# Row maxima through TensorE transposes in a quantised feed-forward stage

**Profile.** The page is one execution under the profiler, slowest core; times in us unless marked ns, Lnnn a source line. Parts: engine busy times, 40 slices in busy tenths (PEclk is TensorE's granted clock), DMA queues, the critical chain, the costliest instruction groups (busy, mean ns, idle before and its releaser), DMA issues.

```text
span 233.3 us, 3873 instructions; the slowest of 8 cores (227.6 to 233.3 us)
## 1 busy us (share of the span) xinstructions
PE 188.0 (81%) x1490; PEld 120.5 (52%) x1490; DVE 154.3 (66%) x300; ACT 151.4 (65%) x215; POOL 55.6 (24%) x85
## 2 busy tenths in 40 slices
PE   0358479999999989999999799999865995197470
PEld 0245344576475755647655487765653894033230
DVE  0666858246513565675567863778799999997952
ACT  3444969573865632798997758887688458570552
POOL 0221585991810000000223000104400003401432
PEclk9999679999999985999999959999997999559996
DMA  5999945315050000059600000000000000000022
GB/s 140 301 261 272 276 162 181 117 63 180 4 174 8 0 0 3 0 195 313 217 0 4 0 3 0 4 0 3 0 0 0 3 1 0 0 3 0 0 90 90
DMA packets 9026, 17.89 MB, mean 77 GB/s; under 512 B 1064, under 2 KB 2600, under 8 KB 8496
## 3 DMA queue, kind: packets, MB, share of 16 engines
q1 hardware_dynamic: 9008, 17.65, 23.8%
HBM read 16.60 MB, written 1.05 MB: 76 GB/s over the span
## 4 chain that ended last, share of the span: by engine, by line
PE 65%; DVE 22%; ACT 5%; DMA 3%; issue 2%; SPq 1%; POOL 0%; DVEq 0%; POOLq 0%
DVE work L1131 7%; PE ps_o L1578 5%; PE ps_y L1436 5%; PE ps_f L1640 5%; PE ps_y L1535 4%; PE ps_f L1659 4%; DMA work<-in_xn 3%; DVE parts L1140 3%; DVE parts L1157 3%; PE ps_f L1608 2%; PE ps_f L1457 2%; PE ps_o L1418 2%; PE ps_x L1608 2%; PE ps_z L1418 2%; PE ps_f L1366 2%; PE ps_x L1366 2%
## 5 line engine op out<-in xcount | busy, mean ns | idle before, releaser
L440 POOL TENSOR_TENSOR parts<-oT,parts 128x256 f16<-128x256 f32 x8 | 6.2, 784 | 83.4 <-ACT parts L524 83.4
L1068 DVE TENSOR_REDUCE nmax<-ps_x 128x2 f32<-128x512 f32 (+1 forms) x24 | 15.9, 685 | 9.9 <-PE ps_x L1511 5.1
L448 POOL TENSOR_TENSOR work<-work,on 128x1024 f32<-128x1024 f32 x3 | 8.1, 2698 | 42.3 <-ACT on L524 42.3
L1131 DVE SCALAR_TENSOR_TENSOR work<-ps_f,taps,work 128x255 f32<-128x255 f32 x32 | 13.7, 476 | 6.6 <-ACT work L698 6.2
L394 POOL TENSOR_TENSOR sm<-sm,halves 128x1 f32<-128x1 f32 (+1 forms) x14 | 10.6, 756 | 31.2 <-DVE sm L946 21.5
L1640 PE MATMUL ps_f<-ctxb,w 128*128 128x256 f16 x128 | 15.2, 273 | 2.9 <-DVE work L1131 2.9
L534 ACT ACTIVATE junk8a<-rawb 128x2048 int8<-128x2048 f32 x8 | 15.2, 1900 | 2.7 <-DMA rawb<-in_w1T 2.7
L1659 PE MATMUL ps_f<-w,work 128*128 128x512 fp8e4 x32 | 10.1, 486 | 7.9 <-ACT work L524 7.9
L540 ACT ACTIVATE q8a<-rawb,wsc 128x2048 int8<-128x2048 f32 x8 | 15.7, 1991 | 0.0
L1640 PEld LDWEIGHTS ps_f<-ctxb,w 128*128 128x128 fp8e4 x128 | 12.1, 98 | 5.4 <-DVE work L1131 3.4
L1140 DVE TENSOR_REDUCE parts<-work 128x256 f32<-128x3072 f32 (+1 forms) x4 | 14.5, 3674 | 0.0
(11 more groups left out here) (267 smaller groups left out, 491.4 us busy)
## 6 DMA issues: line engine op xcount, KB each, us to landing
rawb<-in_w1T SPq DMA_DIRECT2D x4, 1024.0 KB, 5.4
rawb<-in_w2T SPq DMA_DIRECT2D x4, 1024.0 KB, 6.5
xin<-in_x SPq DMA_DIRECT2D x2, 512.0 KB, 7.5
work<-in_xn SPq DMA_DIRECT2D x2, 512.0 KB, 8.8
ctxb<-in_ctxT SPq DMA_DIRECT2D x2, 512.0 KB, 9.9
rawb<-in_WkT SPq DMA_DIRECT2D x1, 1024.0 KB, 12.7
rawb<-in_WvT SPq DMA_DIRECT2D x1, 1024.0 KB, 9.4
rawb<-in_WqT SPq DMA_DIRECT2D x1, 1024.0 KB, 12.9
```

The source lines that it names most:

```text
L1068: dve.tensor_reduce(dst, ps_x[:, (3 * u + s) % 2].rearrange("p (g k) -> p g k", g=heads), AX.X, ALU.max).then_inc(d_mx, 1)
L1131: last = stt(dst, src, taps[:, ht, tap:tap + 1], dst, ALU.mult, ALU.add)
```

**Timings so far.**

| what | value |
|---|---|
| time, median of 3 runs | 236.74 us (235.94 to 237.32) |
| the profiled execution | 235.1 us, span of its slowest core 233.3 us |
| TensorE busy | 188.0 us (81%) |
| VectorE busy | 154.3 us (66%) |
| ScalarE busy | 151.4 us (65%) |
| GpSimd busy | 55.6 us (24%) |
| 70 to 100, 100 to 130, 130 to 160 us | TensorE busy 29.04, 30.00, 28.44 us |
| 175 to 190 us | TensorE 12.35, VectorE 14.55, ScalarE 9.28 us |
| 190 to 205 us | TensorE 7.08, VectorE 14.72, ScalarE 10.72 us |
| 205 to 220 us | TensorE 11.34, VectorE 13.41, ScalarE 5.36 us |
| granted TensorE clock, same three stretches | 0.89, 0.80, 0.86 |
| chain that ended last | TensorE 65%, VectorE 22%, ScalarE 5%, DMA 3% |

**Reference program.**

```python
def reference(x, ctx, G, Wq, bq, Wk, bk, Wv, bv, Wp, bp, w1, conv_w, conv_b, w2):
    # x, ctx: (16, 256, 512); G: (256, 512)
    x = layernorm(x + trajectories(x, G))           # windows of 8 differences, softmax against G
    x = layernorm(x + cross_attention(x, ctx, ...)) # 16 heads of 32, causal, out @ Wp.T + bp
    return layernorm(x + ffn(x))

def ffn(x):                                         # hidden size 2048
    h = bit_linear(x, w1)
    h = depthwise_conv1d(h, conv_w, conv_b)         # 3 taps along the sequence
    h = silu(h)
    return bit_linear(h, w2)

def bit_linear(x, w):
    scale = 127 / max(max(abs(x), axis=-1), 1e-5)   # one scale per row
    xq = clip(round(x * scale), -128, 127) / scale
    wq = ternary(w)                                 # scaled by the mean of abs(w)
    return xq @ wq.T
```

**Patch.** The activations themselves are turned, 128x128 tile by tile, by TensorE into two PSUM banks (`ps_h`), four tiles to a bank; VectorE takes the absolute maximum along each bank, and a short reduction over the four groups gives the row maxima. In the attention, the denominators (equal on the 32 rows of a head) are turned by full transposes like the numerators, where small matmuls against every 32nd column of the identity picked them before. The calls of SyncE's loads and of all engines are put in another order, throughout the kernel.

```diff
-        hm = [w[:, 0:2 * S].rearrange("p (k s) -> p k s", k=2) for w in swords]
+        hmx = sb("hmx", [P, B, TT, NGRP])
-        ps_n = ps_z[:, 128:384]
-        ps_d = ps_z[:, 384:392]
+        ps_n = ps_z[:, 0:256]
+        ps_d = ps_z[:, 256::HD]
+        ps_h = [ps_o[:], ps_z[:]]
...
-            def hid_max(c, half):
-                groups = slice(HG * (NGRP - 1), HT) if half else slice(0, HG * (NGRP - 1))
-                dve.wait_ge(c_h[c], NGRP - 1 + half)
-                dve.tensor_reduce(hm[c][:, half], h[c][:, groups].rearrange("p t s -> p s t"), AX.X, ALU.max,
-                                  apply_absolute_value=True).then_inc(f_mx[c], 1)
+            def hid_max(f, grp):
+                for t in range(TT):
+                    dve.wait_ge(f_mt[f], TT * grp + t + 1)
+                    dve.tensor_reduce(hmx[:, f, t, grp:grp + 1], ps_h[t], AX.X, ALU.max, apply_absolute_value=True
+                                      ).then_inc(f_mx[f], 1)
...
             def hid_scales(f):
-                dve.wait_ge(f_mt[f], 1)
-                ch.link(dve.tensor_reduce(m[:, 2], ps_c[f][:, 0].rearrange("p (t q) -> p t q", t=TT), AX.X, ALU.max))
+                dve.wait_ge(f_mx[f], TT * NGRP)
+                ch.link(dve.tensor_reduce(m[:, 2], hmx[:, f], AX.X, ALU.max))
...
             def att_outT(u):
-                for T in range(2):
-                    pe.transpose(ps_n[:, T * P:(T + 1) * P], on[:, u % 2, T * P:(T + 1) * P], ident[:])
-                for T in range(2):
-                    last = mm(ps_d[:, 4 * T:4 * T + 4], on[:, u % 2, S + T * P:S + (T + 1) * P], ident[:, ::HD],
-                              start=True, stop=True)
+                for T in range(4):
+                    last = pe.transpose(ps_z[:, T * P:(T + 1) * P], on[:, u % 2, T * P:(T + 1) * P], ident[:])
...
-            def hid_maxT(f):
-                pe.wait_ge(f_mx[f], 2)
-                for t in range(TT):
-                    for half in range(2):
-                        o = (2 * t + half) * P
-                        last = pe.transpose(ps_c[f][:, 0, o:o + P], hm[f][:, half, t * P:(t + 1) * P], ident[:])
-                last.then_inc(f_mt[f], 1)
+            def hid_maxT(f, grp):
+                pe.wait_ge(c_h[f], grp + 1)
+                for t in range(TT):
+                    if grp:
+                        pe.wait_ge(f_mx[f], TT * (grp - 1) + t + 1)
+                    elif f:
+                        pe.wait_ge(f_mx[0], TT * (NGRP - 1) + t + 1)
+                    else:
+                        pe.wait_ge((d_ev, d_on)[t], NQ)
+                    for i in range(HG):
+                        last = pe.transpose(ps_h[t][:, i * P:(i + 1) * P], h[f][:, HG * grp + i, t * P:(t + 1) * P],
+                                            ident[:])
+                    last.then_inc(f_mt[f], 1)
... the end of TensorE's order
             ffn_up(1, 3)
-            hid_maxT(0)
             ffn_up(1, 4)
             ffn_up(1, 5)
+            hid_maxT(0, 3)
             ffn_up(1, 6)
             ffn_up(1, 7)
             diag_row(0)
+            hid_maxT(1, 0)
+            hid_maxT(1, 1)
+            hid_maxT(1, 2)
+            hid_maxT(1, 3)
             ffn_down(0, 0)
             ffn_down(0, 1)
+            diag_row(1)
             ffn_down(0, 2)
-            hid_maxT(1)
             ffn_down(0, 3)
-            diag_row(1)
... the end of VectorE's order
+            hid_max(0, 0)
             up_sides(0, 7)
-            hid_max(0, 0)
             hid_max(0, 1)
+            quantise(7)
             up_sides(1, 0)
             up_sides(1, 1)
             up_sides(1, 2)
+            hid_max(0, 2)
             up_sides(1, 3)
+            hid_max(0, 3)
+            up_sides(1, 4)
             hid_scales(0)
-            up_sides(1, 4)
             up_sides(1, 5)
+            hid_max(1, 0)
             up_sides(1, 6)
+            hid_max(1, 1)
             up_sides(1, 7)
             hid_mult(0, 0)
+            hid_max(1, 2)
             hid_mult(0, 1)
-            hid_max(1, 0)
-            hid_max(1, 1)
+            hid_max(1, 3)
             hid_scales(1)
-            last_sum(0, 0)
-            last_sum(0, 1)
             hid_mult(1, 0)
             hid_mult(1, 1)
             hid_mult(1, 2)
+            last_sum(0, 0)
+            last_sum(0, 1)
... SyncE's loads
             load_x(0)
+            load_window()
+            load_biases()
             load_x(1)
+            stage(0)
             load_ctx(0)
             load_taps()
-            load_window()
-            stage(0)
             load_masks()
+            stage(1)
             load_ctx(1)
-            load_biases()
-            stage(1)
```

More of the change, by code:

```diff
@@ L487, in _ @@
             all_ones()
-            unit_half()
             lengths(0)
@@ L494, in _ @@
             split_low(1)
+            ctx_low(1)
             rstd_traj(0)
             weights(1)
-            ctx_low(1)
+            unit_half()
             split_low(2)
@@ L608, in proj_high @@
                     act.wait_ge(b_pe[b], PART[kind] + t + 1)
+                    act.wait_ge(v_pe[b], 1)
                     copy(x1T[b][:, 0, 2 * t:2 * t + 2], ps_t[b][:, t].rearrange("p (t s) -> p t s", t=2)
@@ L749, in _ @@
             squares(1)
+            bias_high()
+            diff_high(1)
             traj_tanh(1)
             traj_exp(0)
-            diff_high(1)
             ctx_high(0)
@@ L755, in _ @@
             weights_high(0)
-            ctx_high(1)
             split_high(0)
-            bias_high()
             window_high(0)
+            traj_exp(1)
             own_high(1)
-            traj_exp(1)
+            split_high(1)
             weights_high(1)
-            split_high(1)
             split_high(2)
             split_high(3)
+            ctx_high(1)
+            window_high(1)
             traj_norm(0)
-            window_high(1)
             proj_high("k", 0, 0)
             proj_high("k", 0, 1)
-            weight_mean(0)
             proj_high("x", 0, 0)
@@ L773, in _ @@
             heads_even("k", 0, 0)
-            weight_mean(1)
[L775 to L779, removed]
+            heads_even("k", 0, 1)
+            traj_norm(1)
+            proj_high("k", 1, 0)
+            weight_mean(0)
+            heads_even("k", 1, 0)
+            proj_high("k", 1, 1)
+            weight_mean(1)
             weight_mean(2)
@@ L783, in _ @@
             proj_high("q", 0, 1)
+            heads_even("q", 0, 0)
             heads_even("k", 1, 1)
-            heads_even("q", 0, 0)
+            proj_high("x", 1, 0)
             heads_even("q", 0, 1)
-            proj_high("x", 1, 0)
+            att_rowmax(0)
             proj_high("x", 1, 1)
-            att_rowmax(0)
             att_exp(0, 0)
@@ L800, in _ @@
             quantise(2)
+            proj_high("q", 1, 0)
             att_rowmax(2)
-            proj_high("q", 1, 0)
             proj_high("q", 1, 1)
@@ L805, in _ @@
             att_exp(2, 0)
+            att_high(0)
+            heads_even("q", 1, 0)
             att_exp(2, 1)
-            heads_even("q", 1, 0)
             att_exp(2, 2)
+            heads_even("q", 1, 1)
+            att_rowmax(3)
             quantise(3)
-            att_rowmax(3)
-            att_high(0)
-            heads_even("q", 1, 1)
+            att_high(1)
             att_exp(3, 0)
@@ L815, in _ @@
             att_evict(2)
-            att_high(1)
             att_exp(3, 2)
@@ L820, in _ @@
             att_rowmax(4)
+            att_high(2)
             weight_mean(5)
-            att_high(2)
             att_high(3)
@@ L826, in _ @@
             att_exp(4, 0)
+            att_exp(4, 1)
             mid_norm(0, 0)
-            att_exp(4, 1)
+            mid_norm(0, 1)
             att_exp(4, 2)
-            mid_norm(0, 1)
+            quantise(4)
             att_evict(4)
+            att_rowmax(5)
             x_ints(0)
-            att_rowmax(5)
-            x_high(0)
             att_exp(5, 0)
             att_exp(5, 1)
+            att_rowmax(6)
+            att_high(4)
             att_exp(5, 2)
+            att_exp(6, 0)
+            x_high(0)
+            att_evict(5)
+            att_exp(6, 1)
+            att_exp(6, 2)
             x_transposed(0, 0)
             x_transposed(0, 1)
[L840 to L845, removed]
-            quantise(5)
[L847 to L851, removed]
+            att_evict(6)
+            att_rowmax(7)
+            quantise(5)
             att_exp(7, 0)
             att_exp(7, 1)
-            att_evict(6)
+            up_centre(0, 0)
             att_exp(7, 2)
-            quantise(6)
-            att_evict(7)
+            up_centre(0, 1)
             att_high(5)
             att_high(6)
+            att_evict(7)
+            up_centre(0, 2)
+            att_high(7)
             up_centre(0, 3)
-            att_high(7)
+            quantise(6)
+            silu(0, 0)
             quantise(7)
-            silu(0, 0)
             up_centre(0, 4)
@@ L866, in _ @@
```

(150 more changed lines are left out.)

**Effect.** New time over old: 0.944, so faster.

The kernel takes 222.88 us after, median, against 236.34 us before: a ratio of 0.944 (95% interval 0.9385 to 0.9495). In the profiled executions the span of the slowest core falls from 233.3 to 221.0 us. I predicted 232.2 us with a range from 227.5 to 238.0: the direction was right, the size was not.

The account below looks back on a forecast made before the run. VectorE was taken to set the pace from 175 us to the end. Gains of 2.5 us there, 1 us from denominators and perhaps 1 us from loads and packing, 4.5 of 236.7, gave 232.2 us, range 227.5 to 238.0.

Parts of the forecast that it names:

- the part that the forecast rested on: From 175 us to the end: VectorE sets the pace, TensorE has room, and the change acts mainly there.
- The step that failed: Attention, 70 to 160 us: TensorE is busy for 87.5 of 90 us, so reordering there can win little.
- Denominators: Attention: two transposes in place of four short matmuls save 0.1 us a quad, 1 us in all.
- Packing of the attention: Attention: closer packing, together with earlier loads, saves perhaps 1 us more.
- the loads: Earlier loads, together with closer packing of the attention, save perhaps 1 us more.
- The end of the kernel: From 175 us: VectorE relieved by 6 us, 1.2 taken back, batch 1's scales 5 us sooner; 2.5 us gained.
- The forecast of 685 ns for one maximum: End of kernel: each 128x512 maximum out of PSUM takes 685 ns; eight a batch, 5.5 us, replace 7.27 us.
- TensorE has room for the 64 transposes: End of kernel: a batch adds 32 transposes, 3.6 us of TensorE, where it idles.
- the transposes keep the clock up: End of kernel: the extra transposes should keep TensorE's granted clock up, within the 2.5 us gain there.
- the end of the down projections: 64 matmuls in a row from near 207 us end near 223 or 226, against 225.2 before.
- The way to the slower side: End of kernel: clock stays low, 64 matmuls cost 0.34 us each, last ends near 229.5; 240 us; chance of slower 0.13.

**Why the direction was right and the size wrong.**

The prediction said 4.5 us faster, 232.2 us, and the kernel became 13.5 us faster by the medians, 12.3 us by the profiled spans. The direction was no luck, as the part that the forecast rested on did gain: the new maxima alone made the kernel 3.2 us shorter behind batch 1's output projection and 4.6 us faster by the medians (230.57 against 235.13 us). The larger part of the gain came from a mechanism that the prediction did not have.

**Main cause: two stretches at half clock are gone from the attention, about 6.2 us of the 12.3 on the slowest core.** Before, TensorE's granted clock fell from 1.00 to 0.50 (2.4 to 1.2 GHz) near 134 us on all eight cores, and near 86 us on three of them, the slowest among them. In the changed kernel it stays at 1.00 from 70 to 160 us on all eight. A fall costs 3.0 to 3.2 us on the path: with only the denominators turned the new way, the stretch from batch 0's q projection to batch 1's output projection took 79.9 us on cores without a fall and 83.1 us on cores with one; before, it took 84.0 us with one and 87.0 with two. That the clock is the cause is shown by one run: the kernel before, with every call in its place and 12 matmuls added whose results nobody reads, where TensorE waited, lost both falls and took 229.83 us instead of 235.43. The windows agree with the price: 10 us at a mean of 0.66 are 6.8 us at half clock, or 3.4 us of full-speed time lost. The Trainium skill, "TensorE: Matmul & The Clock Gate", Terms, puts the penalty at the throttled time times the share of pulses withheld, which at half rate is half; the trace agrees within 0.4 us (3.0 to 3.2 against 3.4).

**The step that failed** was "in the attention TensorE is busy for 87.5 of the 90 us, so reordering there can win little". The 87.5 us are right, but busy time at half clock holds less work: from 131 to 138 us all 7 us were busy at a mean clock of 0.52 as at 1.00, with 59 matmuls in the one (the changed kernel with the old denominators) and 111 in the other (the changed kernel). The very view by windows that gave the 87.5 us showed beside it a granted clock of 0.89 from 70 to 100 us and from 130 to 160 us, which is up to 2 x 30 x 0.11 = 6.6 us to be won there. I had read the clock only for the end of the kernel. The stretch before batch 1's output projection gained 8.7 us on the slowest core where I had counted 2. Its terms:

- Denominators: 0.1 us a quad (a unit of four heads) was predicted, 1 us in all. By themselves they gave about that, 84.0 - 3.2 - 79.9 = 0.9 us, if the second fall cost the 3.2 us that the first did. But the four 4-column matmuls a quad also decided whether the clock fell near 130 us. Turned back alone in the changed kernel they brought that fall to all eight cores and 3.8 us (226.70 us); replaced alone in the kernel before they took it away on seven and shortened it on the eighth, 3.9 us (231.23 us).
- Packing of the attention: on cores without a fall, 79.9 us with the new denominators in the old order, 78.4 with them in the new order, so 1.5 us. With the loads I had put 1 us on it; the loads gave nothing (on the slowest core batch 0's q projection starts at 71.9 us before and after). The new order also removes the first fall: with the old denominators in it, no core fell near 86 us.
- Sum for the slowest core, which had both falls: 6.2 + 0.9 + 1.5 = 8.6 us, against 8.7 measured. The terms are differences along one chain of runs, so that they add up is no check of them. What checks the falls is the run with the added matmuls, 5.6 us, with some 0.7 us of the added work left on the path by estimate (81.5 us, against 84.0 - 3.2).

**The end of the kernel went much as predicted, and gained 1.1 us more.** The mechanism was that VectorE sets the pace there, that eight maxima out of PSUM replace two strided ones, 7.27 us a batch, and that batch 1's scales come 5 us sooner while the down projection then limits. Counted from batch 1's output projection the scales came after 48.3 us instead of 54.1, 5.8 us sooner. Predicted were 2.5 us; the part from batch 1's output projection to the end became 3.6 us shorter (74.4 to 70.8). With the maxima changed alone the kernel took 230.57 us, and that part 71.2. The forecast of 685 ns for one maximum was right (684), as was that TensorE has room for the 64 transposes: in three places it waited for the maxima between them, 5.4 us in all. Wrong was that the transposes keep the clock up: it fell near 193 us, where TensorE waited 1.72 and 2.86 us between groups of them. Mis-sized was the end of the down projections: I expected 64 matmuls from 207 us to 223 at best, that is, to end 64 us after batch 1's output projection; they ended 62.7 us after it. Four cores of the kernel before took 75.8 us for this part and not 74.4; what makes that difference was not tested.

**The way to the slower side did not come.** It had the clock stay low through the 64 matmuls at 0.34 us each (from 207 us they would end at 228.8, and not at the 229.5 that was stated). The clock was at half from about 193 to 199 us (a mean of 0.77 from 190 to 205 us), and the first 16 of them took 4.61 us, 0.29 each. But the last 28 took 6.21 us, 0.22 each, at 1.00.

**What to carry to other kernels.**

Before calling a stretch bound by TensorE, multiply its busy time by the granted clock: a window with 3.00 of 3.00 us busy at 0.50 holds the work of 1.5 us at full clock. What to look for is what stands just ahead of it; here that was waits of TensorE and matmuls 4 columns wide. Compare cores: before, core 0 took 232.9 us at a mean clock of 0.915 and core 2 228.5 us at 0.940, with the same program, and that could have been read before any change was made. A cheap test is to put matmuls whose result nobody reads where TensorE waits, into a PSUM bank that is free; if the kernel becomes faster, another order, wider instructions or useful work for the gap are worth trying.

**What the runs showed that I had not expected.**

- Here the clock fell after waits of under half a microsecond. In the changed kernel with the old denominators, the longest waits just before the clock fell near 131 us were 0.45 to 0.46 us each, and the stretch from 119 to 131 us was 10.62 us busy of 12. The Trainium skill, "TensorE: Matmul & The Clock Gate", A second HAM failure mode: psum-queue depth-cycling, tells of a kernel in which frequent short idles between groups of matmuls make the clock go up and down; this trace agrees in that the fall came after short waits only. The waits are not the whole of it, as the changed kernel has the same waits and no fall.
- The busy time was equal and the clock was not. That stretch and the changed kernel's were both busy for 10.62 us, and the clock fell only in the one whose denominators were matmuls of 128x4, to a mean of 0.52 against 1.00 from 131 to 138 us. The profile shows a 128x4 matmul as busy for 0.25 us, nearly as long as a 128x128 transpose (0.27). What about the small ones makes the difference was not tried.
- Equal work falls or does not from core to core: near 86 us three of eight cores did before, and five of eight with the new denominators alone; none did in the new order or with the added matmuls. What sets that was not settled. The changed kernel's eight cores all took 78.3 to 78.4 us for the attention part, where those of the kernel before took 84.0 or 87.0.
